# First factors copied into PSUM, ten tiles split, and most of their rests made by GpSimd

**Profile.** The page is one execution under the profiler, slowest core; times in us unless marked ns, Lnnn a source line. Parts: engine busy times, 40 slices in busy tenths (PEclk is TensorE's granted clock), DMA queues, the critical chain, the costliest instruction groups (busy, mean ns, idle before and its releaser), DMA issues.

```text
span 1101.8 us, 10385 instructions
## 1 busy us (share of the span) xinstructions
PE 1070.9 (97%) x3144; PEld 583.4 (53%) x3144; DVE 1005.8 (91%) x522; ACT 550.7 (50%) x2222; POOL 316.2 (29%) x193
## 2 busy tenths in 40 slices
PE   2799999999999999999999999999999999999999
PEld 1355555555555555554555555555555555555555
DVE  3699999999999999999999999999999999999972
ACT  0445555544456554456554455554445645445634
POOL 6889888899989000000000000000000000000000
PEclk9899999999999999999999999999999999999999
DMA  7976555667655556654456654446664445665300
GB/s 229 348 269 250 205 201 216 218 257 257 235 196 193 183 207 228 229 181 154 172 181 229 230 204 155 170 161 227 229 223 165 162 158 209 228 229 178 110 20 1
DMA packets 70733, 217.48 MB, mean 197 GB/s; under 512 B 11907, under 2 KB 12676, under 8 KB 70548
## 3 DMA queue, kind: packets, MB, share of 16 engines
q1 hardware_dynamic: 62340, 202.25, 51.2%
q0 software_dynamic: 6976, 12.07, 3.5%
q10 hardware_dynamic: 1360, 2.49, 0.6%
HBM read 174.82 MB, written 8.39 MB: 166 GB/s over the span
## 4 chain that ended last, share of the span: by engine, by line
PE 94%; DVE 2%; DMA 2%; issue 1%; ACT 0%; POOL 0%; SPq 0%; DVEq 0%
PE x_ps L465 92%; DVE feat L330 1%; PE x_ps L472 1%; PE x_ps L524 1%; DMA xa<-x 1%; DVE rest L314 1%; DMA roll<-rows 1%; ACT x L384 0%; PE x_ps L515 0%; PE x_ps L514 0%; POOL gathered L174 0%; DMA gathered<-in_table,idx 0%; DMA rows<-gathered 0%; DMA offs_sb<-in_offs 0%; PE x_ps L532 0%
## 5 line engine op out<-in xcount | busy, mean ns | idle before, releaser
L465 PE MATMUL x_ps<-feat,w_sb 128*128 128x512 f32 x1664 | 742.9, 597 | 27.9 <-DVE feat L290 21.2
L330 DVE TENSOR_TENSOR feat<-xa,roll 128x2048 f32<-128x2048 f32 x256 | 579.5, 2287 | 38.7 <-PE x_ps L465 38.1
L465 PEld LDWEIGHTS x_ps<-feat,w_sb 128*128 128x128 f32 x1664 | 314.5, 191 | 383.4 <-issue 366.5
L375 ACT ACTIVATE part<-feat 128x2048 fp32r<-128x2048 f32 (+1 forms) x128 | 217.2, 1698 | 161.9 <-DVE feat L330 161.9
L174 POOL DMA_INDIRECT gathered<-in_table,idx x128 | 281.5, 2199 | 38.9 <-issue 38.6
L314 DVE TENSOR_TENSOR rest<-feat,part 128x2048 fp32r<-128x2048 f32 (+1 forms) x128 | 258.3, 2018 | 4.8 <-ACT part L375 4.8
L393 ACT ACTIVATE x_ps<-x_ps,b_sb 128x64 f32<-128x64 f32 x512 | 148.3, 297 | 124.0 <-PE x_ps L465 124.0
L465 PE MATMUL x_ps<-part,w_part 128*128 128x512 f32 x448 | 178.7, 480 | 0.0
L384 ACT ACTIVATE x<-x_ps,b_sb 128x64 f32<-128x64 f32 x512 | 153.3, 397 | 3.0 <-PE x_ps L472 3.0
L284 DVE TENSOR_TENSOR feat<-same,roll 128x2048 f32<-128x2048 f32 x62 | 141.7, 2286 | 9.5 <-DMA roll<-rows 9.3
L365 ACT ACTIVATE part_x<-feat_x 128x512 fp32r<-128x512 f32 x32 | 20.2, 632 | 251.0 <-DVE feat_x L296 251.0
(11 more groups left out here) (26 smaller groups left out, 65.2 us busy)
## 6 DMA issues: line engine op xcount, KB each, us to landing
roll<-rows SPq DMA_DIRECT2D x256, 512.0 KB, 6.6
xa<-x SPq DMA_DIRECT2D x62, 512.0 KB, 3.6
same<-rows SPq DMA_DIRECT2D x32, 512.0 KB, 4.2
x_sides<-rows SPq DMA_DIRECT2D x120, 128.0 KB, 5.5
rows<-gathered POOLq DMA_DIRECT2D x60, 128.0 KB, 5.6
gathered<-in_table,idx POOLq DMA_INDIRECT x128, 6.2
w_sb<-in_w SPq DMA_DIRECT2D x1, 1024.0 KB, 5.4
x_sides<-rows ACTq DMA_DIRECT2D x8, 128.0 KB, 7.0
```

The lines of the kernel that those rows point to most:

```text
L330: nc.vector.tensor_tensor(feat2[:, slot:slot + 2, :], xa[:, i, :].unsqueeze(1).to_broadcast([P, 2, N]), roll[:, u % BS, j:j + 2, :], ALU.m ...
L375: nc.scalar.activation(part[:, k % GRING, 0:n, :], feat2[:, slot:slot + n, :], ACT.Copy).then_inc(s_part, 1)
L465: last = nc.tensor.matmul(ps[:, c * BANK:(c + 1) * BANK], w, x[:, c * BANK:(c + 1) * BANK], start=start, stop=stop)
```

**Starting point.**

- time, median of 3: 1102.95 us (1102.66 to 1103.83)
- the profiled execution: 1103.56 us, span 1101.8 us
- TensorE busy: 1070.9 us (97%)
- VectorE busy: 1005.8 us (91%)
- ScalarE busy: 550.7 us (50%)
- GpSimd busy: 316.2 us (29%)
- granted TensorE clock, mean: 0.997
- first TensorE matmul starts: 21.17 us
- one gather by GpSimd, at 10.57 us: 0.95 us
- one drain of 16 samples by ScalarE, 475.70 to 480.59 us: 4.9 us
- one gather by GpSimd, mean of 128: 2.20 us

**Computes.**

```python
def _cin_layer(h, h0, W, b):
    Wr = W.reshape(W.shape[0], Hn, Mn)
    x = jnp.einsum('bhd,bmd,ohm->bod', h, h0, Wr) + b[None, :, None]
    return jax.nn.relu(x)
h0 = inputs                        # e: (512, 32, 64), gathered from 32 tables by ids
x1 = _cin_layer(h0, h0, W1, b1)    # W1: (128, 32 * 32)
next_hidden = x1[:, :64]
direct1 = x1[:, 64:]
direct2 = _cin_layer(next_hidden, h0, W2, b2)    # W2: (128, 64 * 32)
z = jnp.sum(jnp.concatenate([direct1, direct2], axis=1), axis=-1)
h = jnp.concatenate([z, dense_ctx], axis=1)
h = jnp.maximum(h @ W_top1 + b_top1, 0.0)
h = jnp.maximum(h @ W_top2 + b_top2, 0.0)
y = h @ W_top3
```

**Patch.**

`xa` and `same` are copied into PSUM by ScalarE, and VectorE's products read their first factor there; both accumulators become single to make room. Ten tiles of a unit are split instead of seven. GpSimd forms seven of the ten rests, VectorE three. Products, parts and rests are held in rings with releases of their own. TensorE takes the passes of layer 2 in a fixed order that mixes whole tiles, part passes and rest passes. The stores of gathered rows move from GpSimd's queue to SyncE's, and the gathers are spread among GpSimd's rests. In the head, the first product of the first 480 samples comes after layer 2 of the last unit instead of before it.

```diff
@@ -29,14 +29,17 @@
 MULT1_FIRST = (0, 1, 2, 3, FAR)
 PAIRS2 = T2 // 2
 RING = 8
-
-SPLIT = ((2, 3), (5,), (10, 11), (12, 13))
-RESTS = (2, 3, 6, 7)
-GRING = 2
-WHOLE = tuple(q for q in range(T2) if not any(q in group for group in SPLIT))
-ORDER2 = WHOLE + tuple(q for group in SPLIT for q in group)
-NW = len(WHOLE)
-PLACE = {q: n for n, q in enumerate(ORDER2)}
+PART_RING, REST_DVE_RING, REST_POOL_RING, REST_ADD_RING = 5, 2, 3, 0
+
+PAIRS = (0, 1, 2, 3, 4, 5, 6, 7)
+PARTS = (0, 2, 3, 4, 5, 6, 8, 10, 13, 12)
+RESTS_DVE = (3, 5, 13)
+RESTS_POOL = (0, 2, 4, 6, 8, 10, 12)
+RESTS_ADD = ()
+MULTS = (("whole", 1), ("part", 3), ("rest", 3), ("rest", 0), ("part", 0), ("part", 2), ("part", 4), ("rest", 5), ("whole", 7), ("rest", 2), ("part", 5), ("rest", 4), ("part", 8), ("whole", 9), ("part", 6), ("rest", 6), ("whole", 11), ("rest", 8), ("part", 10), ("part", 12), ("rest", 13), ("whole", 14), ("part", 13), ("rest", 10), ("rest", 12), ("whole", 15))
+WHOLE = tuple(q for q in range(T2) if q not in PARTS)
+NP, NW = len(PARTS), len(WHOLE)
+MADE = [2 * PAIRS.index(q // 2) + q % 2 for q in range(T2)]
...
-        part = sb("part", [P, GRING, 2, N], F32R)
-        rest = sb("rest", [P, GRING, 2, N], F32R)
+        part = sb("part", [P, PART_RING, N], F32R)
+        rest_dve = sb("rest_dve", [P, REST_DVE_RING, N], F32R)
+        rest_pool = sb("rest_pool", [P, REST_POOL_RING, N], F32R)
...
-        x1_ps = pb("x1_ps", [P, 2, N])
-        x2_ps = pb("x2_ps", [P, 2, N])
-        head_ps = x1_ps[:].rearrange("p a (n b) -> p (a n) b", b=B)
-        top2_ps = x2_ps[:, U % 2].rearrange("p (n b) -> p n b", b=B)
-        y_ps = [x2_ps[0:1, (U - 1) % 2, h * BANK:h * BANK + cols.stop - cols.start] for h, cols in enumerate(HEAD_PARTS)]
+        x1_ps = pb("x1_ps", [P, N])
+        x2_ps = pb("x2_ps", [P, N])
+        xa_ps = pb("xa_ps", [P, A_ARR, N])
+        same_ps = xa_ps[:, 1]
+        first_ps = xa_ps[:, 0]
...
+            def form_rest(u, q):
+                pool.wait_ge(s_part, part2(u, q))
+                wait_rest_slot(pool, u, q, RESTS_POOL, REST_POOL_RING)
+                nc.gpsimd.tensor_tensor(rest_pool[:, nth(u, RESTS_POOL, q) % REST_POOL_RING, :], feat2[:, feat_slot(u, q), :],
+                                        part[:, part_slot(u, q), :].bitcast(F32), ALU.subtract).then_inc(s_rest_pool, 1)
...
+            for t in range(U):
+                gather(t + GBS, 3)
+                form_rest(t, 0)
+                form_rest(t, 2)
+                gather(t + GBS, 1)
+                form_rest(t, 4)
+                gather(t + GBS, 2)
+                form_rest(t, 6)
+                form_rest(t, 8)
+                form_rest(t, 10)
+                form_rest(t, 12)
+                gather(t + GBS, 0)
...
+            def store(u):
+                sp.wait_ge(s_gather[u % GBS], (u // GBS + 1) * (16 * NG))
+                for copy in range(2):
+                    sp.dma_start(store_dst(u, copy), gathered[:, u % GBS]).then_inc(s_store[u % GBS], 16)
...
+            def products2(u, p):
+                q = 2 * p
+                i, j = divmod(q, B_ARR)
+                dve.wait_ge(s_xa_ps[i], u + 1)
+                if j >= T1:
+                    rolled(u, j)
+                    rolled(u, j + 1)
+                for tile in (q, q + 1):
+                    n = u * T2 + MADE[tile] - RING
+                    if n >= 0:
+                        unit, last = n // T2, MADE.index(n % T2)
+                        if last in WHOLE:
+                            dve.wait_ge(s_mult2, mult2(unit, "whole", last))
+                        else:
+                            wait_rest(dve, unit, last)
+                slot = feat_slot(u, q)
+                nc.vector.tensor_tensor(feat2[:, slot:slot + 2, :], xa_ps[:, i].unsqueeze(1).to_broadcast([P, 2, N]),
+                                        roll[:, u % BS, j:j + 2, :], ALU.mult).then_inc(s_pair2, 1)
+
+            def form_rest(u, q):
+                dve.wait_ge(s_part, part2(u, q))
+                wait_rest_slot(dve, u, q, RESTS_DVE, REST_DVE_RING)
+                nc.vector.tensor_tensor(rest_dve[:, nth(u, RESTS_DVE, q) % REST_DVE_RING, :], feat2[:, feat_slot(u, q), :],
+                                        part[:, part_slot(u, q), :].bitcast(F32), ALU.subtract).then_inc(s_rest_dve, 1)
...
+                if t >= 1:
+                    form_rest(t - 1, 13)
+                if 1 <= t < U - 1:
+                    products1(t + 1, 0)
+                    products_far(t + 1)
+                products2(t, 0)
+                if 1 <= t < U - 1:
+                    products1(t + 1, 1)
+                    split_far(t + 1)
+                products2(t, 1)
+                products2(t, 2)
+                form_rest(t, 3)
+                products2(t, 3)
+                form_rest(t, 5)
+                products2(t, 4)
+                products2(t, 5)
+                products2(t, 6)
+                products2(t, 7)
+            form_rest(U - 1, 13)
...
+            def round_part(u, *tiles):
+                act.wait_ge(s_pair2, pair2(u, tiles[0] // 2))
+                for q in tiles:
+                    last = held(nth(u, PARTS, q) - PART_RING, PARTS)
+                    if last:
+                        act.wait_ge(s_mult2, mult2(last[0], "part", last[1]))
+                        wait_rest(act, *last)
+                slot, feat = part_slot(u, tiles[0]), feat_slot(u, tiles[0])
+                if part_slot(u, tiles[-1]) == slot + len(tiles) - 1:
+                    nc.scalar.activation(part[:, slot:slot + len(tiles), :], feat2[:, feat:feat + len(tiles), :],
+                                         ACT.Copy).then_inc(s_part, len(tiles))
+                else:
+                    for q in tiles:
+                        nc.scalar.activation(part[:, part_slot(u, q), :], feat2[:, feat_slot(u, q), :],
+                                             ACT.Copy).then_inc(s_part, 1)
+
+            def copy_xa(u, i):
+                act.wait_ge(s_xa[i], (u + 1) * 16)
+                if i == 1 and u + 1 < U:
+                    act.wait_ge(s_pair1, made1(u + 1, T1 - 1))
                 elif u >= 1:
-                    act.wait_ge(s_mult2, mult2(u - 1, SPLIT[k - GRING][-1]))
-                nc.scalar.activation(part[:, k % GRING, 0:n, :], feat2[:, slot:slot + n, :], ACT.Copy).then_inc(s_part, 1)
+                    act.wait_ge(s_pair2, half2(u - 1, i))
+                nc.scalar.activation(xa_ps[:, i], xa[:, i], ACT.Copy).then_inc(s_xa_ps[i], 1)
+
+            def copy_same(u):
+                act.wait_ge(s_same[u % SS], (u // SS + 1) * 16)
+                if u >= 2:
+                    act.wait_ge(s_pair2, half2(u - 2, 1))
+                nc.scalar.activation(same_ps, same[:, u % SS], ACT.Copy).then_inc(s_same_ps, 1)
...
+            round_far(1)
+            copy_xa(0, 0)
+            for t in range(U):
+                if 1 <= t < U - 1:
+                    round_far(t + 1)
                 if t >= 1:
-                    drain2(t - 1, first)
+                    drain2(t - 1, range(UB))
                 round_part(t, 0)
-                round_part(t, 1)
-                if t >= 1:
-                    drain2(t - 1, second)
-                drain1(t + 1, range(UB))
-                round_part(t, 2)
-                round_part(t, 3)
+                round_part(t, 2, 3)
+                round_part(t, 4)
+                round_part(t, 5)
+                copy_xa(t, 1)
+                if t + 1 < U:
+                    drain1(t + 1, range(UB))
+                round_part(t, 6)
+                round_part(t, 8)
+                round_part(t, 10)
+                round_part(t, 13)
+                round_part(t, 12)
+                if t + 2 < U:
+                    copy_same(t + 2)
+                if t + 1 < U:
+                    copy_xa(t + 1, 0)
...
+            def whole(u, q):
+                pe.wait_ge(s_pair2, pair2(u, q // 2))
+                chunks(x2_ps, w2_sb[:, WHOLE.index(q), :], feat2[:, feat_slot(u, q), :],
+                       ("whole", q) == MULTS[0], ("whole", q) == MULTS[-1]).then_inc(s_mult2, 1)
+
+            def part_pass(u, q):
+                k, x = PARTS.index(q), part[:, part_slot(u, q), :]
+                pe.wait_ge(s_part, part2(u, q))
+                chunks(x2_ps, w2_part[:, k, :], x, ("part", q) == MULTS[0], False)
+                chunks(x2_ps, w2_rest[:, k, :], x, False, False).then_inc(s_mult2, 1)
+
+            def rest_pass(u, q):
+                wait_rest(pe, u, q)
+                if q in RESTS_DVE:
+                    x = rest_dve[:, nth(u, RESTS_DVE, q) % REST_DVE_RING, :]
+                else:
+                    x = rest_pool[:, nth(u, RESTS_POOL, q) % REST_POOL_RING, :]
+                chunks(x2_ps, w2_part[:, PARTS.index(q), :], x, False, ("rest", q) == MULTS[-1]).then_inc(s_mult2, 1)
+
             def layer2(u):
-                ps = x2_ps[:, u % 2]
-                if u >= 2:
-                    pe.wait_ge(s_x2, u - 1)
```

(224 more changed lines are left out.)

26 lines of the change are left out of this document (9 added, 17 removed).

**Outcome.** The edit cost 3.0% of the run time.

| | before | after |
|---|---|---|
| time, median | 1102.81 us (1102.03 to 1103.83) | 1135.74 us (1135.37 to 1136.49) |
| span of the profiled execution | 1101.8 us | 1134.2 us |
| TensorE busy | 1070.9 us (97%) | 1048.9 us (92%) |
| VectorE busy | 1005.8 us (91%) | 1008.4 us (89%) |
| ScalarE busy | 550.7 us (50%) | 734.0 us (65%) |

The kernel became slower: ratio 1.0296, 95% interval 1.0284 to 1.0309. TensorE is busy for 22 us less, and the span is 32 us longer.

What follows compares the result with a forecast made beforehand. TensorE was taken to bound the kernel, busy for all of a unit's 32.70 us. 1102.95 - 29 (split tiles) + 5 (1 start, 1 tail, about 3 small stalls) = 1079 us, range 1069 to 1104.

Steps and rivals of the forecast that it cites:

- The gain of the split tiles: TensorE, steady units: three more split tiles, at 1.41 us instead of 1.71, remove 0.9 us a unit, about 29 us over 32 units.
- VectorE gives up four single rests ... and falls to about 27: VectorE, steady units: four fewer single rests save about 4.6 us a unit, from 31.27 to about 27.
- The rival: GpSimd's rests and VectorE's operations delay each other: a rest 3.6 us or more, GpSimd over 34 a unit, about 1145; chance 0.15.
- The cost of a GpSimd rest: GpSimd, seven rests a unit: estimated 2.2 us each; up to 3.3 us each allowed before GpSimd sets the pace.
- The single accumulators: Single PSUM tiles put one 4.9 us ScalarE drain inside layer 1's 7.3 us, where it should be hidden.
- The start: Start of the kernel: 1 us added for the copies into PSUM.
- small stalls: Whole kernel: about 3 us added to the forecast time for small stalls.

**Why the prediction was wrong.**

It forecast 1079 us, faster; the kernel took 1135.74 us, slower than 1102.81.

- **The gain of the split tiles was right.** It took 0.9 us a unit off TensorE by pricing a whole tile at 1.71 us and a split one at 1.41. TensorE's unit was 32.70 us before. In the changed kernel with GpSimd made to wait for one VectorE rest it is 31.74, a gain of 0.96 us, and that kernel takes 1083.45 us.
- **The step that failed: "VectorE gives up four single rests ... and falls to about 27" us a unit.** That summed VectorE's instructions at the length they have when GpSimd is quiet. The rest of tile 13 (the rounding remainder of one of the ten split tiles) costs 1.22 us of work and took 5.65 to 5.68 us in 27 of the 32 units, because GpSimd had just begun the third of four rests in a row and VectorE was let in only after the fourth. VectorE was busy for 311.09 of 330 us, or 31.8 us a unit. TensorE, which needs this rest next, waited 1.68 us for it in one steady unit, and the unit took 33.70 us instead of 31.74, which turns the gain of 0.96 us into a loss of 1.0. **This is the main cause of the outcome:** with GpSimd made to wait until VectorE's rest of tile 13 is done, and nothing else changed, that rest took 1.22 us and the kernel 1083.45 us instead of 1135.74. The 52.3 us between them are what 27 units with 1.96 us each come to, 52.9 us. With the hold gone the forecast sum for VectorE was near: 287.40 of 330 us, or 27.6 a unit.
- **It is a wait for a turn and not a shared rate.** Cut to 64 of its 1024 columns, the same rest still took 4.68 us and ended 0.08 us after GpSimd's run of rests. In that run GpSimd was not slowed (9.43 us for four, and 4.73 for two with VectorE's rest out of the way). The Trainium skill (SBUF — State Buffer, Who interferes with whom) states that "A DVE instruction with two SBUF inputs contends with a GpSimd instruction that reads SBUF", and that one with at most one SBUF input, outside VectorE's 2-port modes, does not; the trace agrees, with 5.66 against 1.22 us for two SBUF inputs and an unchanged 2.28 us for the products with one factor in PSUM.
- **The rival was named, but priced on the wrong engine.** The strongest way to a slower kernel was that the two engines hold each other up, with a GpSimd rest at 3.6 us or more, GpSimd over 34 us a unit and 1145 us. That they hold each other up came true. The price did not: a rest took 2.57 us on average, and GpSimd was busy for only 223.18 of 330 us and was never the limit. It was VectorE's one badly placed instruction, with TensorE right behind it. That the time came within 10 us of 1145 is luck. A chance of 0.15 was low: the gathers' 0.95 us when early and 2.20 on average already pointed at these two engines delaying each other.
- **The cost of a GpSimd rest was no problem.** Up to 3.3 us had been allowed for; four in a row took 9.43 us, 2.36 each. The Trainium skill (GPSIMD Engine Reference, Elementwise — side-by-side cycle accounting) has 4497 ns for 2048 elements, by which 1024 would take an estimated 2.2 us; the trace is near that.
- **The single accumulators were hidden, but for one place.** In steady units TensorE never waited for a drain. Before the last unit's layer 2, where no layer 1 of a next unit stands in between, it waited 4.9 us, once. The start also lost more than the 1 us forecast: in the first 60 us TensorE was busy for 27.7 us in the kernel with the added wait, instead of 31.8. These two are most of why that kernel lies 4 us above the 1079 forecast; the 3 us set aside for small stalls were hardly used.

**What to carry to other kernels.**

When work moves to GpSimd beside a busy VectorE, list VectorE's instructions that read both operands from SBUF, and place each against GpSimd's: a sum of busy times does not show that one of 1.2 us can take 5.7. Giving VectorE one operand in PSUM removes the meeting (2.28 us a pair instead of 3.37 here); where it can't be removed, let the engine with slack wait on purpose: one added wait on GpSimd made this kernel 52 us faster.

**What the hardware showed that was not expected.**

- **How long VectorE is held goes with when its instruction starts.** Its rest of tile 13 starts 0.11 to 0.17 us after the start of a GpSimd rest in 27 units, and is held through that rest and the next one. In three of the last four units, where GpSimd has no gathers left to issue, it starts 0.47 to 0.50 us after, and is held through that rest alone. Here are one such rest, the GpSimd rest that it meets, and TensorE's two marks of the unit:

```profile
...
1040.17 2.98 DVE L386 TENSOR_TENSOR rest_dve<-feat,part 128x1024 fp32r<-128x1024 f32 x1
...
1039.67 2.39 POOL L216 TENSOR_TENSOR rest_pool<-feat,part 128x1024 fp32r<-128x1024 f32 x1
...
1023.82 0.49 PE L569 MATMUL x_ps<-split_x,w1x_split 64*128 64x512 f32 x2
...
1055.56 0.49 PE L569 MATMUL x_ps<-split_x,w1x_split 64*128 64x512 f32 x2
...
```

  That unit takes 1055.56 - 1023.82 = 31.74 us, in the kernel after itself and with nothing changed: a start a few tenths of a microsecond later goes with a unit 2 us shorter. Why the early one is not let in between two rests stays open; no run moved this start alone.
- GpSimd is held as well. VectorE's rest of tile 3 comes while the first of two GpSimd rests runs, gets its turn between them, and the two take 5.72 us instead of about 4.75. With layer 2's first factor in SBUF the engines take turns like this again and again: four pairs in a row take 15.40 us and four rests 15.62.
- The instruction's own record hides the wait: it shows as 5.66 us of busy VectorE and not as idle time, so the engine's busy share barely moved (91% to 89%) while it did less work.
- GpSimd's gathers depend on what VectorE does too: 2.20 us on average before, 1.34 with first factors in PSUM, 2.04 with layer 2's factor back in SBUF. In the kernel after, the gather that begins at 508.24, while VectorE's rest of tile 13 still runs, takes 1.77 us, and the next one 0.95. So VectorE's operations on two SBUF operands delay them as well.
